# An adapter, MLP and attention chain on one core: a re-ordered transition, and scores through three PSUM bank pairs from step 14 of the first attention body

## The edit

- From step 14 of body 0 on, transposed and plain scores take `fill_pair`, `ST` and `S` in turn. A score matmul then waits for what was in its pair three uses before.
- The split of the feed-forward weights moves from steps 8 to 23 of body 0 to steps 22, 25, 27 and 29, and for the last two pieces to steps 12 and 13 of body 1; GpSimd's order follows.
- Sequence 0's values are written straight into `v`, without a copy by VectorE; the normalisation of sequence 1 moves from step 0 of body 0 into the last unit but three of the second stage; the last scales of the quantisation are found in step 1 and not in the second stage; the two late down projections sit in steps 1 and 8 (0 and 13 before), the second in bank `T`.
- ScalarE does a small Exp ahead of the last `copy_quant` of the second stage. The last two sequences are centred in steps 4 and 16 (6 and 17 before). In body 0 the transposes of the maxima of groups 2 to 4 come one step earlier. One wait of the loads at the kernel's start stands ahead of two weight loads.

```diff
@@ sync
+        sp.wait_ge(up_lo_ready, 2 * DC)
         for n in (2 * G_QKVO, 2 * G_QKVO + 1):
             load_weights(n)
-        sp.wait_ge(up_lo_ready, 2 * DC)
@@ mlp scalar, behind the last body
+        act.activation(ms[:, 1:2], ms[:, 0:1], ACT.Exp)
         copy_quant(LAST, 2)
@@ mlp vector
-                if u % 2:
+                if u % 2 and (b, u) != (LAST, 7):
                     find_scales(b, u // 2)
@@ mlp gpsimd, norm_scale
             pool.wait_ge(mv_ready, b * 4 + 4)
+            wait(pool, xc_ready, b * 4)
@@ transformer
+    TURN = 14
+    turn = lambda step, plain: (k.fill_pair, ST, S)[(2 * (step - TURN) + plain) % 3]
-    M_MS_1, M_NEGATE = (7, 3), (7, 6)
-    DOWN_2, QUANT_3, QT_3, DOWN_3, CENTRE = 0, 3, 6, 13, (6, 17)
-    FFN = (8, 11, 14, 17, 20, 23)
+    M_MS_1, M_NORM_1, M_NEGATE = (6, 7), (7, 4), (7, 6)
+    DOWN_2, SCALES_3, QUANT_3, QT_3, DOWN_3, CENTRE = 1, 1, 3, 6, 8, (4, 16)
+    FFN = ((0, 22), (0, 25), (0, 27), (0, 29), (1, 12), (1, 13))
+    def negate_at(b, g):
+        return NEGATE - (b == 0 and g > 0)
@@ tensor
-                wait(pe, max_ready, n)
+                wait(pe, *(free or (max_ready, n)))
@@
-                wait(pe, exp_ready, n)
+                wait(pe, *(free or (exp_ready, n)))
@@
-                    last = pe.matmul(ST[:, a, :],
+                    last = pe.matmul(pair[:, a, :],
@@ weigh_values
-                    pe.wait_ge(v_ready, b + 1)
+                    pe.wait_ge(*((v_ready, b) if b else (vn_ready, 2)))
@@ body
-                    if attend:
+                    if attend and b == 0 and step >= TURN:
+                        if step == TURN:
+                            claim(0, max_ready, LEAD + STEPS - 1)
+                            claim(1, max_ready, LEAD + STEPS - 1)
+                        scores_t(b, g, i, turn(step, 0), (max_ready, LEAD - 1 + step))
+                        scores(*ahead(b, step), turn(step, 1), (exp_ready, step))
+                    elif attend:
@@
                         if step == DOWN_3:
-                            claim(0, k.m_y, NB * 4)
-                            down(LAST, 3, M[0])
+                            claim("T", k.m_y, NB * 4)
+                            down(LAST, 3, T)
@@ scalar
-                    v_next[:, 2 * i:2 * i + 2, 0:NH * VW]
+                    (v_next if b else v)[:, 2 * i:2 * i + 2, 0:NH * VW]
@@
+                    if (b, step) in FFN:
+                        split_weights(FFN.index((b, step)))
@@ vector
-                        find_max(*ahead(b, step))
+                        find_max(*ahead(b, step), turn(step, 1) if b == 0 and step >= TURN else S)
@@
-                    if step == 1 and attend:
+                    if step == 1 and attend and b:
                         move_v(b)
@@
-                        if step == 0:
+                        if step == 0 and b:
                             normalise_a(b + 1)
@@ gpsimd
-                    for n in range(6):
+                    norm_scale(LAST)
+                    condition(LAST - 1)
+                    condition(LAST)
+                    for n in range(4):
                         rest_weights(n, n + 3)
-                        if n == 2:
-                            norm_scale(LAST)
-                        if n in (1, 3):
-                            condition(LAST - (n == 1))
@@
+                    if b == 1:
+                        for n in (4, 5):
+                            rest_weights(n, n + 3)
```

More of the change, by code:

```diff
@@ L858, in vector @@
             body(b)
-        return add_mlp, centre
+        return add_mlp, centre, find_scales
     def gpsimd(pool, attention):
@@ L964, in adapter_and_mlp @@
     k.m_full, k.m_x1, k.m_x3, k.m_y, k.m_qt = full_ready, x1_ready, x3_ready, y_ready, qt_ready
+    k.m_wl = wl_ready
     k.m_prod, k.m_l0_up, k.m_wt_lo, k.m_value = prod_ready, l0_up, wt_lo_ready, value_mm
@@ L1218, in project_v, with scores @@
                 token_major(fill(b, i), h_t, 2 * i, 1024, v_mm)
-            def scores(b, g, i, pair=S):
+            def scores(b, g, i, pair=S, free=None):
                 jj, t = divmod(i, 4)
@@ L1238, in max_transpose, with scores_t @@
                   .then_inc(max_mm, 1)
-            def scores_t(b, g, i):
+            def scores_t(b, g, i, pair=ST, free=None):
                 t, jj = divmod(i, 2)
@@ L1304, in mlp_in @@
                 n = b * 8 + half * 4 + i
-                if b == 0 and which == 0 and half == 0 and i == 0:
-                    pe.wait_ge(k.m_wt_lo, 2 * (NG - 1))
+                if b == 0 and half == 0 and i == 0:
+                    pe.wait_ge(k.m_wt_lo, 2 * (G_GATE + which) + 4)
                 if i == 0 and which == 0:
@@ L1322, in mlp_out @@
                 part, i = divmod(quarter, 2)
+                if b == 0 and half == 0 and quarter == 0:
+                    pe.wait_ge(k.m_wt_lo, 2 * G_OUT + 4)
                 if quarter == 0:
@@ L1360, in body @@
                         weigh_values(b, g, i // 2 - 1)
-                    if i == NEGATE and attend and (entry or g < 3):
+                    if i == negate_at(b, g) and attend and (entry or g < 3):
                         max_transpose(*((b, g + 1) if g < 3 else (b + 1, 0)))
@@ L1490, in copy_v @@
                 act.wait_ge(v_mm, b * 2 + i + 1)
-                wait(act, v_ready, b)
+                wait(act, v_ready, b - 1)
                 if b == 0:
-                    act.wait_ge(set_ready, 2)
+                    act.wait_ge(set_ready, 4)
                 act.activation(
-                    v_next[:, 2 * i:2 * i + 2, 0:NH * VW]
+                    (v_next if b else v)[:, 2 * i:2 * i + 2, 0:NH * VW]
                     .rearrange("p t (h c) -> p t h c", c=VW)[:, :, :, 0:DH],
@@ L1498, in copy_v, with exp @@
                    .then_inc(vn_ready, 1)
-            def exp(b, g, i):
+            def exp(b, g, i, pair=ST):
                 t, jj = divmod(i, 2)
@@ L1504, in exp @@
                     wait(act, pv_mm, b * 16 + g * 4 + t - 1)
-                act.activation(probs[:, t % 2, 2 * jj:2 * jj + 2, :], ST[:, :, :], ACT.Exp,
+                act.activation(probs[:, t % 2, 2 * jj:2 * jj + 2, :], pair[:, :, :], ACT.Exp,
                                scale=DH ** -0.5).then_inc(exp_ready, 1)
@@ L1541, in body @@
                     if attend:
-                        exp(b, g, i)
+                        exp(b, g, i, turn(step, 0) if b == 0 and step >= TURN else ST)
                     if i == 0 and (leave if g == 0 else attend):
@@ L1558, in body @@
                             copy_quant(LAST, 3, T)
-                        if step in FFN:
-                            split_weights(FFN.index(step))
                     if leave_before and step == 0:
@@ L1738, in body @@
                             add_mlp(LAST, 2)
-                        if step == DOWN_3 + 1:
-                            add_mlp(LAST, 3, M[0])
+                        if step == SCALES_3:
+                            find_scales(LAST, 3)
+                        if step == DOWN_3:
+                            add_mlp(LAST, 3, T)
                         if step in CENTRE:
@@ L1779, in attention @@
                         normalise_a(0)
+                    if at == M_NORM_1:
+                        normalise_a(1)
                     if at == M_ROUND:
@@ L1789, in attention @@
                     negate_max(0, 0)
-            add_mlp, centre = mlp_vector(dve, attention)
+            add_mlp, centre, find_scales = mlp_vector(dve, attention)
             body(0, True, True, False, False)
@@ L1910, in attention @@
                 if at == (5, "end"):
-                    rows = v_next[:, :, 0:NH * VW].rearrange("p t (h c) -> p t h c", c=VW)
-                    pool.memset(rows[:, :, :, DH:VW], 1.0).then_inc(set_ready, 1)
-                    pool.memset(v_next[:, :, NH * VW:VR], 1.0).then_inc(set_ready, 1)
+                    pool.wait_ge(k.m_wl, NB * 2)
+                    for to in (v, v_next):
+                        rows = to[:, :, 0:NH * VW].rearrange("p t (h c) -> p t h c", c=VW)
+                        pool.memset(rows[:, :, :, DH:VW], 1.0).then_inc(set_ready, 1)
+                        pool.memset(to[:, :, NH * VW:VR], 1.0).then_inc(set_ready, 1)
                 if at == (LAST, "bias"):
+                    rms_of_a(1)
                     pool.wait_ge(k.m_l0_up, NB * 2)
                     set_ones((2, 3))
-                if at == (LAST, "end"):
-                    rms_of_a(1)
             rest_weights, norm_scale, condition = mlp_gpsimd(pool, attention)
```

## What the kernel has to compute

```python
x = x + relu(x @ (Wd + dWd).T + bd) @ (Wu + dWu).T + bu        # L0: weights made from cond
h = x * (scale * rsqrt(mean(x * x) + eps))                     # L1
val, gate = split(h @ up_w.T)                                  # 2 x 1024 wide
x = act_quant(val * gelu(gate)) @ weight_quant(down_w).T + x
x = layernorm(x) * weight + bias + tanh(cond @ lin_w.T + lin_b) # L2, then * weight + bias
# L3: a transformer block, 16 heads of width 16
q, k, v = heads(ada_rmsnorm(x) @ W_q.T), ...
attn = softmax(0.25 * q @ k.T)
x = x + a_alpha * (attn @ v) @ W_o.T
x = x + f_alpha * ((silu(c @ gate_w.T) * (c @ hidden_w.T)) @ out_w.T + out_b)
```

## Where the time went without the edit

| what | value |
|---|---|
| median of three runs | 1166.57 us |
| the profiled execution | 1165.66 us, span 1163.8 us |
| TensorE matmul busy | 1080.0 us (93%) |
| VectorE busy | 716.0 us (62%) |
| ScalarE busy | 637.1 us (55%) |
| GpSimd busy | 372.4 us (32%) |
| mean granted TensorE clock | 0.96 |

### Profiler output for the unedited kernel

The page is one execution under the profiler, slowest core; times in us unless marked ns, Lnnn a source line. Parts: engine busy times, 40 slices in busy tenths (PEclk is TensorE's granted clock), DMA queues, the critical chain, the costliest instruction groups (busy, mean ns, idle before and its releaser), DMA issues.

```text
span 1163.8 us, 18652 instructions
## 1 busy us (share of the span) xinstructions
PE 1080.0 (93%) x6950; PEld 728.7 (63%) x6950; DVE 716.0 (62%) x1077; ACT 637.1 (55%) x992; POOL 372.4 (32%) x306
## 2 busy tenths in 40 slices
PE   5638999999998978999999999999999999989978
PEld 2117887787865423666566667666666657647768
DVE  1246877676577676666757665665666665664242
ACT  0205777767665665646645655654564664555431
POOL 0014457455430351312412332321331241223233
PEclk9758999999998889999999999999999999999989
DMA  9991111100321431321221121131132122100000
GB/s 331 407 279 37 37 37 37 38 19 35 93 55 37 146 91 29 109 56 28 84 69 50 65 74 44 38 120 37 38 105 60 29 83 71 50 10 2 10 10 19
DMA packets 49049, 86.37 MB, mean 74 GB/s; under 512 B 9024, under 2 KB 21312, under 8 KB 46720
## 3 DMA queue, kind: packets, MB, share of 16 engines
q1 hardware_dynamic: 44480, 80.99, 21.3%
q10 hardware_dynamic: 4480, 4.20, 1.5%
HBM read 61.82 MB, written 23.07 MB: 73 GB/s over the span
## 4 chain that ended last, share of the span: by engine, by line
PE 65%; DVE 3%; issue 3%; ACT 3%; POOL 1%; POOLq 0%; ACTq 0%; DVEq 0%
PE fill_pair L81 13%; PE bank L1260 11%; PE fill_pair L82 10%; PE fill_pair L83 10%; PE score_pair L1248 9%; PE score_pair L1229 5%; PE bank L1268 1%; DVE maxes L1656 1%; ACT probs L1505 1%; PE score_pair L81 1%; PE score_pair L82 1%; PE score_pair L83 1%; PE bank L1299 1%; PE bank L1184 1%; PE fill_pair L1279 1%
## 5 line engine op out<-in xcount | busy, mean ns | idle before, releaser
L1656 DVE TENSOR_REDUCE maxes<-score_pair 128x2 f32<-128x1024 f32 x244 | 299.0, 1225 | 213.2 <-PE score_pair L1229 212.2
L1505 ACT ACTIVATE probs<-score_pair 128x1024 f32<-128x1024 f32 x256 | 261.6, 1022 | 204.4 <-PE score_pair L1248 204.0
L1824 POOL TENSOR_TENSOR hid_lo<-full_c,hid_hi 128x512 fp32r<-128x512 f32 x64 | 83.3, 1301 | 267.0 <-ACT hid_hi L1535 267.0
L81 PE MATMUL fill_pair<-act_t_hi,wt_hi 128*128 128x256 f32 x512 | 156.7, 306 | 1.4 <-DVE act_t_hi L1633 1.4
L82 PE MATMUL fill_pair<-act_t_lo,wt_hi 128*128 128x256 f32 x512 | 145.2, 284 | 0.0
L83 PE MATMUL fill_pair<-act_t_hi,wt_lo 128*128 128x256 f32 x512 | 145.0, 283 | 0.0
L1260 PE MATMUL bank<-probs,v 128*32 128x512 f32 x1024 | 142.2, 628 | 0.3 <-issue 0.2
L1248 PE MATMUL score_pair<-stack_q,stack_k 49*128 49x512 f32 x512 | 130.2, 504 | 10.5 <-ACT probs L1505 9.5
L81 PEld LDWEIGHTS fill_pair<-act_t_hi,wt_hi 128*128 128x128 f32 x512 | 98.1, 192 | 59.8 <-issue 57.2
L1229 PE MATMUL score_pair<-stack_k,stack_q 48*128 48x512 f32 x488 | 102.9, 417 | 5.9 <-DVE maxes L1656 5.6
L81 PE MATMUL score_pair<-up_hi,h_hi 128*128 128x512 f32 x256 | 105.1, 410 | 2.5 <-POOL h_lo L863 2.5
(11 more groups left out here) (180 smaller groups left out, 2010.9 us busy)
## 6 DMA issues: line engine op xcount, KB each, us to landing
qk_scratch<-split SPq DMA_DIRECT2D x32, 512.0 KB, 2.8
stack_q<-qk_scratch SPq DMA_DIRECT2D x192, 64.0 KB, 2.2
stack_k<-qk_scratch SPq DMA_DIRECT2D x192, 64.0 KB, 2.2
stage<-wdd_t SPq DMA_DIRECT2D x8, 1024.0 KB, 9.2
stage<-wdu_t SPq DMA_DIRECT2D x8, 1024.0 KB, 11.7
xt<-x_t SPq DMA_DIRECT2D x8, 512.0 KB, 3.8
xres<-x SPq DMA_DIRECT2D x8, 512.0 KB, 6.1
wt_raw<-pieces SPq DMA_DIRECT2D x8, 512.0 KB, 4.8
```

Source lines behind the costliest of these rows:

```text
L81: pe.matmul(out, left[0], right[0], start=start, stop=False)
L1505: act.activation(probs[:, t % 2, 2 * jj:2 * jj + 2, :], ST[:, :, :], ACT.Exp, scale=DH ** -0.5).then_inc(exp_ready, 1)
L1656: dve.tensor_reduce(out[:, :, 4 * jj + t], pair[:, :, :], axis=AX.X, op=ALU.max).then_inc(max_ready, 1)
L1824: pool.tensor_tensor(out, value, hi, ALU.subtract)\
```

## Forecast, written ahead of the run

The prediction took TensorE's 29.0 of 37 us busy to bound the stretch from step 14 of the first body; 6 us there plus 3.1 us at the transition, 9.1 us off 1166.6, gave 1157.5 us, range 1150 to 1163.5 us.

## Measured

Faster: a run takes 0.62% less time than it did.

The changed kernel took 1157.75 us (median of six runs, 1155.95 to 1160.88), and the kernel before, on the same chips, 1165.42 us (six runs, 1163.57 to 1167.39). The ratio is 0.9938 with a 95% interval of 0.9921 to 0.9955: about 7.2 us faster. The profiled execution took 1157.09 us, its span is 1155.3 us, 8.5 us less than before's.

What follows compares the result with a forecast made beforehand.

Steps and rivals of the forecast that it cites:

- The turn of the pairs: From step 14 of the first body, three pairs in turn spare fills the wait for the previous step's reader: 6 us.
- only move: The weight splits cost or gain nothing by moving, as ScalarE has room at 22.5 of 37 us.
- The bound: In 404 to 441 us the busiest engine, TensorE at 29.0 of 37 us, bounds the stretch: at most 8 us can go.
- The transition: Ahead of the turn, table load, normalisation and copy of values leave the way between the first steps: 3.1 us.
- nearly all on the path: At the transition the removed 3.15 us count almost fully, as the readers and TensorE take turns there.
- the stretch at half clock: At 370 to 380 us, in the first body; it may shrink, but nothing was counted for it.
- The other side: Late scales delay the last down projection at step 8; TensorE waits some 8 us: 1170 us; chance of slower 0.07.

## Afterwards

### Why the prediction was right, and which of its steps were not

The changed kernel is 0.62% faster: a ratio of 0.9938, 7.2 us, with 1157.75 us measured where 1157.5 was forecast. That the two times lie 0.25 us apart is in part luck. The forecast gain was 9.1 us, more than was measured, and the kernel before came out at 1165.42 us in this measurement, 1.15 us below the 1166.57 us from which the forecast was counted.

In what follows, the lead is how much earlier the Exp of a step starts than in the kernel before, in one profiled execution of each. The main cause of the gain is that TensorE waits less between steps 17 and 29 of the first attention body: they take 18.9 us in place of 26.1, a lead of 7.1 us. Less than half of it comes from the three PSUM pairs in turn; the rest comes mostly from a wait for VectorE that went with the later weight splits. The second cause is a TensorE wait of 1.5 us less at the start of that body, after which the clock stayed up.

**The turn of the pairs, forecast 6 us.** The mechanism is there as forecast: with two fixed pairs a matmul waits for the reader of the step before, and with three in turn it does so less. The turn put into the kernel before, with the last down projection at step 8 and three transposes of maxima one step earlier, as it needs, brought a ratio of 0.9959, 4.8 us. The changed kernel without the turn had a ratio of 0.9961, so 2.7 us less gain (4.8 us by the medians; its ten runs spread over 12 us). So the term was mis-sized by 1 to 3 us. What was wrong is that the forecast put all idle time of these steps down to the pairs. The changed kernel with the Squares of sequence 2 at step 10 takes 18.93 us from step 17 to 29; the same kernel without the turn takes 22.17 us, both at full clock there. So the turn is worth 3.2 us in these 12 steps, 0.27 us a step (1.58 in place of 1.85).

**The weight splits, forecast to "only move".** This step failed: they were put at nothing, because ScalarE has room for them. But GpSimd does the low parts. In the kernel before, the centring of a sequence on VectorE at step 17 fell beside such a part, and one of its four instructions took 2.45 us where the others took 0.40. TensorE then waited 2.54 us for VectorE's reduction, and the clock was 0.70 from 420 to 424 us. The centring took 3.42 us in the two traces with the early splits and 1.37 us in all six with the late ones. The steps 19 to 21 behind it took 7.72 us before, and 3.96 us in the kernel with late splits, early Squares and no turn: 3.8 us, nearly all of the 3.9 us (26.11 less 22.17) by which these 12 steps were shorter without any turn. This is read from the traces; no kernel moved the splits alone, and the centring stands one step earlier in the changed kernel too.

**The exit of the turn, not in the forecast.** At the exit ScalarE does four Squares between two Exps, TensorE waits 2.52 us, its clock is 0.51 for the next 10 us, and 2.0 us of lead go. With these Squares at step 10 the ratio is 0.9907, 3.6 us better than the changed kernel (2.6 us by the medians), and the gain over the kernel before is 10.8 us, above the 9.1 of the forecast: this wait and the low clock behind it are more than the whole miss. At the entry the first matmul of the turn takes the pair that a projection of values has just used, and waits 1.42 us for its copy; the 1.6 us of lead that go there are back by step 17.

**The bound, forecast as TensorE's busy time.** With the clock at 1.0, from 407 to 432 us, TensorE is busy 21.4 of 25 us, VectorE 22.1 and ScalarE 20.4: no engine is full after the change either. The order of the turn makes the plain scores of a step wait for the Exp of the step before, and TensorE shows a wait of 0.38 to 0.65 us for it at six steps in this stretch:

```profile
420.53 0.50 PE L1240 MATMUL fill_pair<-stack_k,stack_q 48*128 48x512 f32 x2 [0.64 <-ACT probs L1526]
...
426.81 0.49 PE L1240 MATMUL score_pair<-stack_k,stack_q 48*128 48x512 f32 x2 [0.54 <-ACT probs L1526]
```

(L1240 is the plain scores.) So the step is held by this loop and not by one engine's busy time alone.

**The transition, forecast 3.1 us.** The size agrees in this trace (3.3 us of lead at step 13), and the step that failed is "nearly all on the path": the forecast took a table load (1.28 us), a normalisation (1.12 us) and a copy (0.75 us) as the gain, and counted nothing for the stretch at half clock. The load is worth 1.4 us at the first Exp, counted from the scores that this Exp reads. But with only the scales of the last quantisation put back into the second stage, and the down projection with them into step 0, the kernel lost 2.3 us by the ratios (0.9958 in place of 0.9938), and its lead at step 13 was nothing, although all three removals were still in. It made up most of this lead again by the second body (7.4 us there, 8.4 in the changed kernel), so leads of two places don't simply add up. What mattered was an edit that the forecast held to be a risk: with the scales and the projection one step later, VectorE frees the projection's bank in time, TensorE doesn't sit idle for 1.5 us, and the clock from 366 to 386 us is 0.91 and not 0.52. The Trainium skill's page "TensorE: Matmul & The Clock Gate", section "A second HAM failure mode: psum-queue depth-cycling", tells of a bf16 kernel whose TensorE idles briefly between groups of matmuls while it goes through PSUM banks, so that its clock swings between the two levels. These traces agree in part: the granted clock fell from 1.0 to between 0.5 and 0.8 behind waits of 1.4 to 2.5 us, but not behind each. Behind the same wait of 1.42 us at the entry of the turn it was 0.51 in the changed kernel and stayed at 1.0 with the scales put back and with the turn alone, and the waits of 0.38 to 0.65 us above left it at 1.0.

**The table load.** Without the early Exp the kernel took 1159.37 us, 1.6 us more by the medians and 0.6 by the ratios. The Trainium skill's page "ScalarE: Activation LUTs", section "What ACT_TABLE_LOAD costs", gives 1283 ns for the load, which is the 1.28 us of the traces, and about 1380 ns for a drain with it. In the kernel before no drain is seen: the copy ahead ends at 364.79 us, the load runs from 364.82 to 366.10 and the Exp starts at 366.11. The measurement decides: the load takes 1.3 us here.

**The other side, forecast as 1170 us.** The late scales did not make TensorE wait for 8 us. The down projection at step 8 costs a lead of 1.0 us there (4.3 to 3.3 us) and no more.

**What stays open.** The normalisation and the copy were not put back alone, nor was the wait at the entry of the turn taken out. The weight splits were not moved alone, and the late scales were not parted from the late projection.

### What to carry to other kernels

When two engines read what a third one fills, count the steps between a fill and the reader it waits for: a third buffer pair is worth its wait per step, here 0.27 us, and no more than the tighter loop lets through. Before all idle time is put down to the pairs, look at what else the readers do: here one VectorE instruction beside a GpSimd one took 2.45 us in place of 0.40, and cost 3.8 us with what followed. Look at both ends of such a stretch, since a single late instruction group on the reader (here four Squares, 3.6 us) can take back a good part of it. Where the granted clock of a stretch is half, look for the wait just before it and price that wait with the slow work behind it, not by its own length; the same wait can leave the clock up in another kernel, so the price is an estimate.

### What the runs showed of the hardware

The low level of the clock can last. In the changed kernel without the turn it stayed at 0.50 for 28 us, with TensorE counted busy for 25.8 of them; the nearly identical kernel with early Squares and no turn, profiled in the same place after a similar wait (1.39 us in place of 2.18), had 0.57 for 4 us and then 1.0. The widest spreads are those of the two changed kernels without the turn, 1157.0 to 1169.3 us with late Squares and 1156.2 to 1169.0 with early ones, ten runs each, while the 26 runs of the kernel before lay within 8.3 us and the six of the changed kernel within 4.9. The profiled executions of the two differ by 12.8 us, and the clock of the first body is the main difference that their traces show. One execution of each was profiled, so that the other slow runs have the same cause is likely but not shown. One run doesn't tell the time of such a kernel.

GpSimd can hold VectorE up. Four centring instructions of 128x256 on VectorE took 1.37 us with GpSimd idle, 2.30 and 3.42 us where they overlapped a GpSimd instruction of 2.35 and 2.47 us; a single one of them took up to 2.45 us in place of 0.40. Not every VectorE instruction is slowed: in the changed kernel the reductions of 128x1024 from PSUM took 1.22 us beside a GpSimd instruction of 2.37 us (411.11 to 413.48 us), as elsewhere.
